# Four expert rows for each arriving token group, paced gathers, later residuals and filler matmuls in a fused Mamba and expert layer

## The edit

The first stage computes four rows instead of two (`FIRST = 4`), with eight weight tiles `wa` instead of four; the later stage begins at half row 8. A gather from the sixth on waits until VectorE has copied the chunk five before it. TensorE multiplies by the identity into unused banks in three places. In the loop over tiles 8 to 12 a residual comes one tile later.

```diff
+FIRST = 4
+    for i in range(4):
+        sb(f"wb{i}", [128, 2048], BF16, R3 + 32768 + 4096 * i)
-        return PS[(2 * s + m) % 6][:, 0:width(s)]
+        return PS[(FIRST * s + m) % 6][:, 0:width(s)]
...
             g.wait_ge(S["op_pe"], NT)
+            for n in range(4, 8):
+                load_w1(g, n)
...
             for c in range(NCH):
-                if c >= 16:
-                    g.wait_ge(S["xt_pe"], c - 15)
+                if c >= 5:
+                    g.wait_ge(S["xt_ve"], c - 4)
                 g.indirect_dma_start(out=T[f"xg{c % 16}"][:], out_offset=None, in_=ln2_tok,
...
+            t.wait_ge(S["t_ve"], NT)
+            pe_warm(t, PS[3][:], yv[:, 0, 0:512], 10)
             t.wait_ge(S["inv_ve"], 1)
             t.matmul(PS[7][:, 256:256 + NCH], T["inv"][:], T["sel"][:], start=True, stop=True).then_inc(S["ix_pe"], 1)
+            pe_warm(t, PS[3][:], yv[:, 0, 0:512], 20)
...
-            for g in range(4, 64):
+            for g in range(8, 64):
...
+        def pe_warm(t, out, rhs, n):
+
+            for _ in range(n):
+                t.matmul(out, T["id_bf"][:], rhs, start=True, stop=True)
...
             for i in range(6):
                 pe_ln_transpose(t, i)
+                if i >= 1:
+                    pe_warm(t, PS[5][:, 0:128], T["id_bf"][:], (16, 16, 6, 2, 4)[i - 1])
...
-            for m in range(2):
-                if s >= 3:
-                    t.wait_ge(S["g_act"], 2 * (s - 3) + m + 1)
+            for m in range(FIRST):
+                n = FIRST * s + m
+                if n >= 6:
+                    t.wait_ge(S["g_act"], n - 5)
...
                 dve_mean(v, t)
                 if t >= 9:
                     dve_affine(v, after, t - 1)
-                dve_residual(v, t - 1)
+                if t != 9:
+                    dve_residual(v, 7 if t == 8 else t - 2)
             dve_bias(v, 13)
             dve_affine(v, after, 12)
+            dve_residual(v, 11)
             dve_bias(v, 14)
             dve_residual(v, 12)
             dve_bias(v, 15)
```

More of the change, by code:

```diff
@@ L221, in build @@
     ab = [T[f"ab{i}"] for i in range(4)]
-    wa = [T[f"wa{i}"] for i in range(4)]
+    wa = [T[f"wa{i}"] for i in range(4)] + [T[f"wb{i}"] for i in range(4)]
     Y = [T[f"Y{i}"] for i in range(8)]
@@ L282, in ps_first @@
     def ps_first(s, m):
-        return PS[(2 * s + m) % 6][:, 0:width(s)]
+        return PS[(FIRST * s + m) % 6][:, 0:width(s)]
     def f1_at(g, s):
-        return NWIN * (g - 2) + turns[g % 2].index(s) + 1
+        return NWIN * (g - FIRST) + turns[g % 2].index(s) + 1
     def wc_at(g, s):
-        return NWIN * (g - 4) + turns[g % 2].index(s) + 1
+        return NWIN * (g - 2 * FIRST) + turns[g % 2].index(s) + 1
     def out_bank(i):
@@ L319, in wq_of @@
     def wq_of(c):
-        return c % 6, 16 * ((20 if c % 6 < 3 else 0) + c // 6 + 1)
+        return c % 6, 16 * ((18, 19, 19, 0, 0, 0)[c % 6] + c // 6 + 1)
     with contextlib.ExitStack() as es:
@@ L334, in build @@
         YI = [S[f"yi{i}"] for i in range(8)]
-        WA = [S[f"wa{i}"] for i in range(4)]
+        WA = [S[f"wa{i}"] for i in range(4)] + [S[f"wb{i}"] for i in range(4)]
         WR = [S[f"wr{i}"] for i in range(8)]
@@ L447, in pool @@
             g.wait_ge(S["xc_act"], 32)
-            for n in range(2, 7):
+            for n in (2, 3, 8, 9, 10):
                 load_w1(g, n)
@@ L470, in pool @@
                                      ).then_inc(GX[c % 16], 16)
-            for n in range(7, 64):
+            for n in range(11, 64):
                 g.wait_ge(S["wc_ve"], wc_at(n - 3, 10))
@@ L515, in load_w1 @@
         def load_w1(g, n):
-            dst, sem = (wa[n], WA[n]) if n < 4 else (wq[(n - 4) % 3], WQ[(n - 4) % 3])
+            dst, sem = (wa[n], WA[n]) if n < 8 else (wq[(n - 7) % 3], WQ[(n - 7) % 3])
             g.dma_start(out=dst[:], in_=dr["w1_t"][n]).then_inc(sem, 16)
@@ L583, in pe @@
             t.reg_load(ereg, T["ewi"][0:1, 0:NWIN])
-            t.wait_ge(S["t_ve"], NT)
             t.wait_ge(S["sp_act"], 64)
@@ L590, in pe @@
                 pe_first_row(t, s, ereg)
-            for g in range(4, 64):
-                if g % 2 == 0 and g <= 12:
-                    pe_order(t, g // 2 - 2)
+            for g in range(8, 64):
+                if g % 2 == 0 and g <= 16:
+                    pe_order(t, g // 2 - 4)
                 for s in turns[g % 2]:
@@ L824, in pe_expert @@
             t.wait_ge(S["wc_ve"], wc_at(g, s))
-            if g == 4 and s == turns[0][0]:
-                t.wait_ge(S["g_act"], 2 * NWIN)
-            if g > 4 and kh == 0 and s < 7:
+            if g == 8 and s == turns[0][0]:
+                t.wait_ge(S["g_act"], FIRST * NWIN)
+            if g > 8 and kh == 0 and s < 7:
                 t.wait_ge(S["g_act"], NWIN * (m - 1) + (s + 8 if s < 4 else s + 1))
@@ L969, in dve @@
                 if s >= 2:
-                    dve_weights(v, 4, turns[0][s - 2], ereg)
+                    dve_weights(v, 8, turns[0][s - 2], ereg)
             for s in turns[0][NWIN - 2:]:
-                dve_weights(v, 4, s, ereg)
-            for g in range(5, 64):
+                dve_weights(v, 8, s, ereg)
+            for g in range(9, 64):
                 for s in turns[g % 2]:
@@ L1203, in dve_weights @@
         def dve_weights(v, g, s, ereg):
-            r = (g - 4) % 3
+            r = (g - 7) % 3
             if s == turns[g % 2][0]:
-                v.wait_ge(WQ[r], 16 * ((g - 4) // 3 + 1))
-            if g >= 5:
-                v.wait_ge(S["f1_pe"], f1_at(g - 2, s) if g >= 6 else 2 * NWIN)
+                v.wait_ge(WQ[r], 16 * ((g - 8) // 3 + 1))
+            if g >= 9:
+                v.wait_ge(S["f1_pe"], f1_at(g - 2, s) if g >= 10 else FIRST * NWIN)
             e = v.snap(ereg[s], min_val=0, max_val=1536)
@@ L1364, in act @@
             for w in range(NWIN):
-                for m in range(2):
+                for m in range(FIRST):
                     act_gelu(s, m, w, creg)
-            for m in range(2, 32):
-                if m < 7:
-                    act_order(s, m - 2, creg, after)
+            for m in range(FIRST, 32):
+                if m < FIRST + 5:
+                    act_order(s, m - FIRST, creg, after)
                 if m == 19:
@@ L1468, in act_gelu @@
         def act_gelu(s, m, w, creg):
-            n = NWIN * m + w if m >= 2 else 2 * w + m
-            s.wait_ge(S["f1_pe"], f1_at(2 * m + 1, w) if m >= 2 else n + 1)
+            n = NWIN * m + w if m >= FIRST else FIRST * w + m
+            s.wait_ge(S["f1_pe"], f1_at(2 * m + 1, w) if m >= FIRST else n + 1)
             if n >= 1:
@@ L1473, in act_gelu @@
             v = s.snap(creg[w], min_val=0, max_val=TOK)
-            ps = ps_slot(w) if m >= 2 else ps_first(w, m)
+            ps = ps_slot(w) if m >= FIRST else ps_first(w, m)
             s.activation(h[:, bass.ds(v + hrow(m), width(w))], ps, AF.Gelu,
```

## What the kernel has to compute

```python
x = x + _layernorm(attn(_layernorm(x)))
x = x + _layernorm(ffn(_layernorm(x)))

def attn(x):                      # 1024 -> 2 x 2048 -> 1024
    xs, z = split(x @ W_in.T)
    xc = silu(causal_conv4(xs) + conv_b)
    a = softplus((xc @ W_x.T)[..., :32] @ W_dt.T + b_dt)
    return (xc * a * silu(z)) @ W_out.T + x

def ffn(x):                       # 4 experts, one per token, 1024 -> 4096 -> 1024
    expert = argmax(x @ W_router)
    h = gelu(x @ W1[expert] + b1[expert])
    return layer_norm(h @ Wo + bo + x) * gamma + beta
```

## Baseline

| What | us |
|---|---|
| Three executions | 1014.38, 1018.58, 1095.55 (median 1018.58) |
| The profiled execution, its own time | 1017.17 |
| Its span on the slowest core (core 3) | 1015.4 |
| Median span of cores 0 to 3 | 1011.5, granted clock 0.961 |
| Median span of cores 4 to 7 | 995.1, granted clock 0.969 |
| Busy on core 3: TensorE, VectorE, ScalarE | 916.4, 643.3, 502.3 |
| 440 to 460 us: TensorE, VectorE busy of 20.0; granted clock | 3.08, 1.44; 0.50 |
| 460 to 480 us: TensorE, VectorE busy of 20.0; granted clock | 14.58, 6.53; 0.66 |
| 980 to 1015.4 us: TensorE, VectorE, ScalarE busy | 3.30, 16.33, 12.64 |

### Profiler output for the unedited kernel

One profiled execution on the slowest core, in us unless ns is written; L12 is line 12 of the kernel. 1 busy time (PEld: TensorE's weight loads), 2 busy tenths in 40 slices (PEclk: granted clock), 3 DMA queues, 4 the chain that ended last, 5 costly groups with the idle time before them and its releaser, 6 DMA issues.

```text
span 1015.4 us, 18411 instructions; the slowest of 8 cores (993.5 to 1015.4 us)
## 1 busy us (share of the span) xinstructions
PE 916.4 (90%) x6373; PEld 540.8 (53%) x6373; DVE 643.3 (63%) x1685; ACT 502.3 (49%) x942; POOL 227.7 (22%) x385
## 2 busy tenths in 40 slices
PE   3999999999999999616999999999999999999970
PEld 2444444443445555305888888888884444444430
DVE  6798777777857887833566666666641210477664
ACT  5566545888747762301465555555551000475533
POOL 4432211111032222251111111111114111155320
PEclk9999999999999999856999999999999999999995
DMA  9976556665188568242477677667779959977621
GB/s 226 208 153 117 88 92 94 105 104 94 32 133 181 144 160 162 95 127 70 67 123 122 114 122 124 117 115 126 121 109 227 188 83 165 165 250 237 201 83 62
DMA packets 54100, 134.68 MB, mean 133 GB/s; under 512 B 7988, under 2 KB 16308, under 8 KB 54007
## 3 DMA queue, kind: packets, MB, share of 16 engines
q0 software_dynamic: 41568, 102.37, 54.3%
q1 hardware_dynamic: 12440, 31.14, 11.5%
HBM read 180.50 MB, written 20.99 MB: 198 GB/s over the span
## 4 chain that ended last, share of the span: by engine, by line
PE 68%; DVE 11%; DMA 6%; issue 5%; ACT 4%; another core or an unknown queue 2%; POOL 2%; DVEq 0%; POOLq 0%; ACTq 0%
PE ps L832 24%; PE ps L653 21%; PE ps L608 10%; PE ps L731 7%; DMA x2g<-x_tok,idxc 2%; PE ps L817 2%; DMA y_out<-Y,idxc 2%; DVE st L857 1%; DMA x<-x_loc 1%; DVE st L858 1%; PE ps L721 1%; DMA win<-w_in_t 1%; ACT junk L1381 1%; DVE Y L1052 1%
## 5 line engine op out<-in xcount | busy, mean ns | idle before, releaser
L653 PE MATMUL ps<-lnT,win 128*128 128x512 bf16 (+1 forms) x1152 | 233.2, 357 | 4.5 <-ACT xs L1428 2.5
L1475 ACT ACTIVATE h<-ps,b1w 128x256 f32 (+1 forms) x352 | 157.3, 447 | 159.3 <-PE ps L832 99.7
L653 PEld LDWEIGHTS ps<-lnT,win 128*128 128x128 bf16 x1152 | 100.6, 98 | 126.0 <-issue 13.8
L832 PE MATMUL ps<-xsT,wc 128*128 128x256 bf16 (+1 forms) x1440 | 136.5, 255 | 0.0
L832 PEld LDWEIGHTS ps<-xsT,wc 128*128 128x128 bf16 x1440 | 123.2, 98 | 11.6
L1211 DVE COPY wc<-wq 128x512 bf16 x360 | 99.7, 297 | 34.7 <-PE ps L832 6.5
L1090 DVE SCALAR_TENSOR_TENSOR acc<-xs,conv_w,acc 128x512 f32<-128x512 bf16 x180 | 121.7, 744 | 0.0
L731 PE MATMUL ps<-wout,y 128*128 128x512 bf16 x512 | 117.6, 383 | 0.0
L1381 ACT ACTIVATE junk<-Y,fsc 128x1024 bf16<-128x1024 f32 x32 | 36.6, 1143 | 159.9 <-DVE fsc L1059 137.3
L608 PE MATMUL ps<-wq,h 128*128 128x512 bf16 x512 | 110.7, 379 | 0.0
L832 PE MATMUL ps<-xsT,wd 128*128 128x256 bf16 x720 | 104.9, 272 | 2.1 <-ACT h L1475 0.3
(11 more groups left out here) (184 smaller groups left out, 1118.2 us busy)
## 6 DMA issues: line engine op xcount, KB each, us to landing
wq<-w_t POOLq DMA_DIRECT2D x60, 512.0 KB, 5.4
x<-x_loc SPq DMA_DIRECT2D x32, 512.0 KB, 6.8
win<-w_in_t POOLq DMA_DIRECT2D x64, 256.0 KB, 4.8
x_tok<-x SPq DMA_DIRECT2D x16, 512.5 KB, 12.2
wq<-wo_t POOLq DMA_DIRECT2D x16, 512.0 KB, 5.7
h<-wo_t POOLq DMA_DIRECT2D x7, 1024.0 KB, 18.8
wout<-w_out_t POOLq DMA_DIRECT2D x8, 512.0 KB, 7.4
ln_tok<-ln SPq DMA_DIRECT2D x16, 256.0 KB, 6.1
```

The costliest lines, as they stand in the source:

```text
L653: ins = t.matmul(PS[q % 4][:, 0:n], win[slot][:, 128 * k:128 * (k + 1)], lnT[:, k, c0:c0 + n], start=(k == 0), stop=(k == 7))
L832: ins = t.matmul(ps_slot(s), wc_place(g, s)[:, 128 * k:128 * (k + 1)], xs_slot(s)[:, 4 * kh + k, :], start=(kh == 0 and k == 0 and s < 7), ...
L1475: s.activation(h[:, bass.ds(v + hrow(m), width(w))], ps, AF.Gelu, bias=T["b1w"][:, 32 * w + m:32 * w + m + 1]).then_inc(S["g_act"], 1)
```

## On the chip

The kernel now needs 2.5% less time.

The changed kernel takes 990.2 us (median of four executions, 989.34 to 992.14) beside 1017.4 us for the kernel before on the same chip. The ratio is 0.9745, 95% interval 0.9714 to 0.9776: 2.5% faster, some 26 us. One execution of the kernel before, at 1095.55 us, stands far from its other three (1014.38 to 1018.58 us) and is not part of the ratio. The profiled execution of the changed kernel took 989.34 us with a span of 987.5 us on its slowest core, 3 again.

What follows compares the result with a forecast made beforehand. TensorE is busy nearly throughout, so gains come only where it idles or runs slowly: token groups' arrival, start, and after its last matmul. Sum: 1018.6 - 22 - 15 - 2 = 980 us, range 967 to 1000.

Steps and rivals of the forecast that it cites:

- The end: After TensorE's last matmul: residuals one tile later no longer wait 3.5 us each for ScalarE's pass; gain 15 us.
- The arrival: Where the token groups arrive: pacing gathers ends an 18 us stall, rows and warming matmuls cover some 4; gain 22 us.
- the stall: Slow die's idle at the token groups' arrival while gathers go unpaced, about 18 us; cure by pacing about 7 in 10.
- Two more expert rows cost nothing in themselves: At the token groups' arrival: the two added rows are free, since they come out of the dense stage later.
- the 4 us for filled pauses and clock: At the token groups' arrival: added rows and warming matmuls cover the remaining pauses and low clock, some 4 us.
- The start: Start of the kernel: warming TensorE may save 2 us of slow matmuls.
- The strongest way to the other side: Stall stays or grows with fewer gathers in flight, larger first rows wait, later stores eat tail gain; about 1005 us.

## Afterwards

### Why the prediction was right and where it missed

The forecast was 980 us with a range of 967 to 1000; measured were 990.2. The direction and both main causes were right, and the sum counted about 12 us too much: some 10 at the arrival of the token groups and 2 at the start.

**Main cause.** Two of the four parts, the later residuals and the paced gathers, make the whole gain. The later residuals alone bring the kernel to 0.9854 of its time, the pacing of the gathers alone to 0.9882; multiplied that is 0.9738, 26.7 us of 1017, and the whole change measured 0.9745. Taken out of the changed kernel, the pacing gives back what it brought: with unpaced gathers it took 0.9864 and one die was 17.4 us behind the other.

**The end: predicted 15 us, measured 14.9 us (1.46% of 1017).** The step was that VectorE, not TensorE, sets the end, because each residual waited 3.54 us for ScalarE's pass over the same tile. With the later residuals alone VectorE began tile 13 at 960.9 instead of 977.6 us while TensorE ended at about the same time. Core 4 shows it best: TensorE ended 4.3 us later after the change, and the core still finished 12.6 us earlier, all of it behind TensorE's end.

**The arrival: predicted 22 us, of which 18 from the stall and 4 from filled pauses and clock; measured about 12 us.** This is the term that was mis-sized. Its first part held: pacing the gathers ends the stall, in which TensorE of the slowest core stood idle for 14.0 and 4.3 us. Before the change TensorE's last matmul ended at 979.2 us on the stalled die and at 961.5 on the other (medians of four cores), 17.7 us apart; after it at 966.7 and 966.6, and no core shows such a wait any more. But the die without a stall became 5.1 us slower, so the slow die gained 12.5 us and not 17.7, and the 4 us on top did not come. Pacing has a price and a remainder of its own as well: put alone into the kernel before, on another chip, it gave 1.2%, some 12 us; there VectorE of the slowest core still waited 8.6 us for releases that no engine of the core explains, and the die without a stall took 2 us longer.

**"Two more expert rows cost nothing in themselves", and the 4 us for filled pauses and clock: measured nothing.** This is the step that failed. The rows' matmuls are indeed only moved, but their weights must be loaded ahead, and the forecast had no term for that. On the slowest core the four loads of 512 KB took 14.0 us to land, the slowest 19.3, and stood ahead of the gathers in GpSimd's queue; the first chunk reached TensorE 7.8 us after its issue, 3.6 before. The Trainium skill, on its page "DMA: Bandwidth & Descriptors", section "SWDGE vs HWDGE vs iDMA", says that only one queue is allocated for the DMAs that GpSimd issues; the trace agrees, as its DMA view of this stretch has one software queue for loads and gathers. With the loads left out (rows 2 and 3 using the weights of rows 0 and 1) the first chunk came after 3.65 us again, and the kernel took 981.0 us, ratio 0.9663; with two rows and no such loads 987.8 us, 0.9728. So four rows are worth 6.6 us, and their loads took it all: the whole change, on another chip, measured 0.9745.

**The start: predicted 2 us from filler matmuls, measured none.** No row that the forecast named prices this term. Without any filler matmuls the kernel took 986.6 us, ratio 0.9717, no more than with them. On core 3 TensorE began its first product at 23.25 us after the change and at 21.88 before: at the start each transpose waits for ScalarE's normalised rows, and fillers do not bring these. At the arrival the fillers did nothing either: the first 32 transposes took 3.75 us with them and 3.80 without (medians of the cores).

**The strongest way to the other side**, a stall that stays and grows with fewer gathers in flight, did not come about: with paced gathers the longest wait of VectorE by that cause was 4.4 us, over all cores of five kernels; unpaced it was 16.1.

**What the stall is, is not settled.** A rival was that VectorE and GpSimd lock each other out. The Trainium skill, page "SBUF — State Buffer", section "Who interferes with whom", says that a copy of VectorE in a 2-port mode and GpSimd exclude each other for a whole instruction. The trace does not bear it out as the cause here: on core 4 of the kernel before, copies of 0.69 us ran among gathers issued every 1.25 us and waited for TensorE alone, and on core 3 the gathers kept a pace of 1.22 us through the stall. VectorE, GpSimd and ScalarE of core 3 all waited for semaphores of TensorE and went on within 0.33 us, up to 22 us after the transposes in question had ended in the records; it looks as if TensorE's signals arrived late. That is not all of it, as TensorE itself was slow: on core 0 single matmuls of one sum, with no wait between them, started 1.4 us apart until the gathers' traffic ended, and the other fourteen then took 3.13 us. On each stalled core the last long wait ended 1 to 5 us after that traffic. So the stall goes with the gathers' traffic; that it is caused by it, and why on one die of a chip alone, no run shows.

### What to carry to other kernels

Read a stall on all cores before pricing it: what the slowest core loses is worth no more than its distance to the next group of cores, and what the change costs those cores comes off. When work is moved forward to fill a pause, price the data that it needs as well, and see what stands behind that data in the same queue: here 2 MB of weights delayed the very gathers whose pause they were to fill. In a chain that goes between two engines tile by tile, let the waiting engine take its last step one tile later; that was worth 15 us for three lines.

### What the runs showed of the hardware that was not expected

- With indirect gathers issued without pause, VectorE of each core of one die lost 15 to 23 us in one to three waits, and the other die nothing of the kind; in all twelve executions of the kernel before under 1,020 us on the two chips of the experiments, the cores of the same die were behind on the same chip. On one chip it was cores 0 to 3, on another cores 4 to 7.
- The stalled engines all waited for TensorE. With the gathers of the changed kernel unpaced, the slowest core's VectorE resumed 13.8 us after the transposes of the first three chunks had ended in the records (450.7 to 464.5). TensorE's own matmuls crawled in that time, 1.4 us from one to the next on core 0 of the kernel before.
- Keeping at most five gathers ahead of VectorE's copies cut the longest such wait from 16.1 us (core 1 of the kernel before) to 4.4 us (pacing alone), at a cost of about 2 us on the die that does not stall (995.3 against 993.4 us).
